# Attention layers 1 and 2: a new order of stages on TensorE, ScalarE and VectorE

## The diff under test

On TensorE the U2 products of a group (`times_u2`) move one pass later and to just behind the first mix; `turn_x1` and `times_u1` move towards the end of the pass, and the denominators move down as well: in layer 1 behind the second projection, in layer 2 behind the second product with the next layer's weights. On ScalarE `take_u` and `take_root` come one pass later, the root stands near the start of a pass, and a one-element exponential (`ready_exp`) follows it, so that both function tables are loaded there; the exponentials stand before the rows that are taken; `norm` comes one pass later and before the last `take_rows`. On VectorE `residual` moves behind `shift`, and `coefficients` comes one pass later.

```diff
--- before.py
+++ after.py
@@ -878,6 +878,7 @@
         w = [sb(f"w{c}", [P, 2, H, R]) for c in two]
         al = [sb(f"al{c}", [P, 2, H, R]) for c in two]
         rden = sb("rden", [P, H, R])
+        warm = sb("warm", [P, 1])
         msg, own = ([sb(f"{s}{c}", [P, R, P]) for c in two] for s in ("msg", "own"))
         hT = [sb(f"hT{b}", [P, G * P]) for b in lanes]
         r = [sb(f"r{c}", [P, R, WROW]) for c in two]
@@ -1099,28 +1100,30 @@
 
                 def slot(j, k):
                     at_lap(lambda n, k, j: mix(n, k, j, 0), j, k, 3)
+                    for u in groups:
+                        at_lap(lambda n, k, j: times_u2(n, k, j, u), j, k, 1)
+                    at_lap(turn_q, j, k, 1)
                     if first:
                         at_lap(lambda n, k, j: turn_in(n, k, j, 0), j, k)
-                    for u in groups:
-                        at_lap(lambda n, k, j: turn_x1(n, k, j, u), j, k)
-                    at_lap(turn_q, j, k, 1)
+                    at_lap(lambda n, k, j: mix(n, k, j, 1), j, k, 3)
+                    at_lap(turn_peak, j, k, 1)
                     if first:
                         at_lap(lambda n, k, j: project(n, k, j, 0), j, k)
-                    at_lap(lambda n, k, j: mix(n, k, j, 1), j, k, 3)
-                    if first:
                         at_lap(lambda n, k, j: turn_in(n, k, j, 1), j, k)
-                    at_lap(turn_peak, j, k, 1)
-                    for u in groups:
-                        at_lap(lambda n, k, j: times_u1(n, k, j, u), j, k)
                     at_lap(lambda n, k, j: multiply(n, k, j, 0), j, k, 3)
                     if not first:
                         at_lap(spread_logits, j, k)
-                    at_lap(denominators, j, k, 1)
+                    for u in groups:
+                        at_lap(lambda n, k, j: turn_x1(n, k, j, u), j, k)
                     if first:
                         at_lap(lambda n, k, j: project(n, k, j, 1), j, k)
-                    at_lap(lambda n, k, j: multiply(n, k, j, 1), j, k, 3)
+                        at_lap(denominators, j, k, 1)
+                        at_lap(lambda n, k, j: multiply(n, k, j, 1), j, k, 3)
+                    else:
+                        at_lap(lambda n, k, j: multiply(n, k, j, 1), j, k, 3)
+                        at_lap(denominators, j, k, 1)
                     for u in groups:
-                        at_lap(lambda n, k, j: times_u2(n, k, j, u), j, k)
+                        at_lap(lambda n, k, j: times_u1(n, k, j, u), j, k)
 
                 laps(pe, slot, 3)
 
@@ -1178,6 +1181,10 @@
                     act.wait_ge(var, n * many + (u + 1))
                     nc.scalar.activation(rstd[c][u][:, 0, :], aggr[c][u][:, :, 1], ACT.Sqrt, bias=K["eps"][:, :]).then_inc(root, 1)
 
+                def ready_exp(n, k, j):
+
+                    nc.scalar.activation(warm[:, :], K["eps"][:, :], ACT.Exp)
+
                 def norm(n, k, j, u):
                     i, c = k % LAP, k % 2
                     act.wait_ge(coefs, n * many + (u + 1))
@@ -1187,27 +1194,28 @@
                     ins.then_inc(fin_done, 1)
 
                 def slot(j, k):
+                    for u in groups:
+                        at_lap(lambda n, k, j: take_u(n, k, j, u), j, k, 1)
                     at_lap(lambda n, k, j: rectify(n, k, j, 0), j, k, 3)
+                    for u in groups:
+                        at_lap(lambda n, k, j: take_root(n, k, j, u), j, k, 2)
+                    if groups:
+                        at_lap(ready_exp, j, k, 1)
                     if first:
                         at_lap(lambda n, k, j: take_dT(n, k, j, 0), j, k)
+                    at_lap(lambda n, k, j: rectify(n, k, j, 1), j, k, 3)
+                    if first:
+                        at_lap(lambda n, k, j: take_projections(n, k, j, 0), j, k)
+                        at_lap(lambda n, k, j: take_dT(n, k, j, 1), j, k)
+                    at_lap(exponentials, j, k, 1)
+                    at_lap(lambda n, k, j: take_rows(n, k, j, 0), j, k, 3)
                     for u in groups:
                         at_lap(lambda n, k, j: take_x1(n, k, j, u), j, k)
                     if first:
-                        at_lap(lambda n, k, j: take_projections(n, k, j, 0), j, k)
-                    at_lap(lambda n, k, j: rectify(n, k, j, 1), j, k, 3)
-                    if first:
-                        at_lap(lambda n, k, j: take_dT(n, k, j, 1), j, k)
-                    for u in groups:
-                        at_lap(lambda n, k, j: take_u(n, k, j, u), j, k)
-                    at_lap(lambda n, k, j: take_rows(n, k, j, 0), j, k, 3)
-                    at_lap(exponentials, j, k, 1)
-                    if first:
                         at_lap(lambda n, k, j: take_projections(n, k, j, 1), j, k)
                     for u in groups:
-                        at_lap(lambda n, k, j: take_root(n, k, j, u), j, k, 1)
+                        at_lap(lambda n, k, j: norm(n, k, j, u), j, k, 3)
                     at_lap(lambda n, k, j: take_rows(n, k, j, 1), j, k, 3)
-                    for u in groups:
-                        at_lap(lambda n, k, j: norm(n, k, j, u), j, k, 2)
 
                 laps(act, slot, 3)
 
@@ -1309,16 +1317,16 @@
                     v.drain().then_inc(coefs, 1)
 
                 def slot(j, k):
-                    for u in groups:
-                        at_lap(lambda n, k, j: residual(n, k, j, u), j, k, 1)
                     at_lap(logits, j, k, 1)
                     at_lap(divide, j, k, 2)
                     at_lap(peaks, j, k, 1)
                     at_lap(build_same, j, k)
                     at_lap(shift, j, k, 1)
+                    for u in groups:
+                        at_lap(lambda n, k, j: residual(n, k, j, u), j, k, 1)
                     at_lap(weigh, j, k, 2)
                     for u in groups:
-                        at_lap(lambda n, k, j: coefficients(n, k, j, u), j, k, 1)
+                        at_lap(lambda n, k, j: coefficients(n, k, j, u), j, k, 2)
 
                 nc.vector.memset(q[:, :], 0.0)
                 nc.vector.memset(peak[:, :], 0.0)
```

## The computation

```python
def gat_conv(x, src, dst, n, W, att_src, att_dst, bias, concat):
    H, C = att_src.shape
    xp = (x @ W).reshape(n, H, C)
    a_src = jnp.einsum('nhc,hc->nh', xp, att_src)
    a_dst = jnp.einsum('nhc,hc->nh', xp, att_dst)
    e = jax.nn.leaky_relu(a_src[src] + a_dst[dst], NEG_SLOPE)
    m = jax.ops.segment_max(e, dst, num_segments=n)
    ex = jnp.exp(e - m[dst])
    s = jax.ops.segment_sum(ex, dst, num_segments=n)
    alpha = ex / s[dst]
    out = jax.ops.segment_sum(xp[src] * alpha[:, :, None], dst, num_segments=n)
    out = out.reshape(n, H * C) if concat else out.mean(axis=1)
    return out + bias
...
h = jax.nn.relu(gat_conv(x, src, dst, n, W1, as1, ad1, b1, True))
h = jax.nn.relu(gat_conv(h, src, dst, n, W2, as2, ad2, b2, True))
return gat_conv(h, src, dst, n, W3, as3, ad3, b3, False)
...
upd_in = jnp.concatenate([h, agg], axis=1)
return jax.nn.relu(upd_in @ U1 + c1) @ U2 + c2
```

## Baseline

| what | value |
| --- | --- |
| median of 3 runs | 5697.44 us (5697.18 to 5703.08) |
| the profiled execution | 5700.36 us, span 5698.6 us |
| busy share: PE, PEld | 77%, 66% |
| busy share: DVE, ACT, POOL | 58%, 47%, 55% |
| mean granted TensorE clock | 0.881 |

### One profiled run, no edit

One profiled execution on the slowest core, in us unless ns is written; L12 is line 12 of the kernel. 1 busy time (PEld: TensorE's weight loads), 2 busy tenths in 40 slices (PEclk: granted clock), 3 DMA queues, 4 the chain that ended last, 5 costly groups with the idle time before them and its releaser, 6 DMA issues. The chain is left out here.

```text
span 5698.6 us, 106568 instructions
## 1 busy us (share of the span) xinstructions
PE 4392.6 (77%) x29107; PEld 3754.2 (66%) x29392; DVE 3278.5 (58%) x12098; ACT 2684.9 (47%) x5352; POOL 3109.7 (55%) x3164
## 2 busy tenths in 40 slices
PE   4689999948777777488888455554999979888886
PEld 3588899947777776477777443333999965444443
DVE  4356666634444443455555477777777756555654
ACT  2356666625555554245554354442666643333332
POOL 1467777763333331444444276642666647777776
PEclk9799999968888888588888777786999989999998
DMA  7999977734444443355565387772656643323331
GB/s 105 180 289 316 306 226 227 223 114 134 122 130 133 128 127 99 107 166 160 162 170 158 93 242 222 219 212 82 192 185 189 185 130 104 95 92 95 95 96 61
DMA packets 871008, 907.96 MB, mean 159 GB/s; under 512 B 193677, under 2 KB 601301, under 8 KB 870720
## 3 DMA queue, kind: packets, MB, share of 16 engines
q1 hardware_dynamic: 681776, 746.88, 43.6%
q0 software_dynamic: 88576, 156.29, 10.5%
q10 hardware_dynamic: 100368, 1.61, 1.6%
HBM read 482.26 MB, written 430.59 MB: 160 GB/s over the span
## 5 line engine op out<-in xcount | busy, mean ns | idle before, releaser
L946 POOL DMA_INDIRECT a_src<-table,k_src_i x392 | 372.8, 951 | 611.5 <-DVEq L1292 503.9
L1882 POOL TENSOR_TENSOR c_z<-c_sd,c_al 128x512 f32<-128x512 f32 x392 | 437.7, 1149 | 358.6 <-DVEq L1980 176.9
L946 POOL DMA_INDIRECT a_src<-table,k_gsrc_t_i x392 | 373.3, 952 | 435.1 <-DVEq L1292 325.1
L606 POOL DMA_INDIRECT d_xd<-in_x,k_dst_i x392 | 373.0, 952 | 319.2 <-issue 128.9
L1549 POOL DMA_INDIRECT w_src<-table,k_gsrc_i x392 | 374.8, 956 | 192.0 <-issue 101.5
L2152 POOL DMA_INDIRECT out_rows<-e_fin,k_first_i x392 | 387.3, 988 | 125.2 <-issue 118.8
L611 POOL DMA_INDIRECT table<-k_slot,k_mapped_i x392 | 383.0, 977 | 126.8 <-issue 126.8
L2145 POOL DMA_INDIRECT e_src<-table,k_gsrc_i x392 | 384.2, 980 | 119.5 <-issue 118.3
L1904 PE MATMUL c_pm<-k_W,c_zT 128*128 128x128 f32 x3136 | 413.7, 275 | 0.0
L1904 PEld LDWEIGHTS c_pm<-k_W,c_zT 128*128 128x128 f32 x3136 | 380.8, 192 | 0.0
L1942 ACT ACTIVATE c_zT<-c_pz 128x512 f32<-128x512 f32 x392 | 233.7, 596 | 268.9 <-PE c_pz L1895 268.9
(11 more groups left out here) (455 smaller groups left out, 12280.9 us busy)
## 6 DMA issues: line engine op xcount, KB each, us to landing
table<-d_r SPq DMA_DIRECT2D x196, 288.0 KB
table<-a_r SPq DMA_DIRECT2D x98, 576.0 KB, 4.1
table<-d_r SPq DMA_DIRECT2D x196, 272.0 KB
d_xin<-in_x SPq DMA_DIRECT2D x196, 256.0 KB
table<-d_x SPq DMA_DIRECT2D x196, 256.0 KB
a_ids<-edge_dst_row SPq DMA_DIRECT2D x98, 512.0 KB, 6.0
w_own<-table SPq DMA_DIRECT2D x98, 288.0 KB
a_dst<-table SPq DMA_DIRECT2D x49, 544.0 KB
```

The source lines that it names most:

```text
L606: g.indirect_dma_start(xd[i][:, t, :], None, A["x"][:, :], bass.IndirectOffsetOnAxis(ap=K["dst_i"][:, n * MG + t:n * MG + t + 1], axis=0)) ...
L946: g.indirect_dma_start(S[i][:, t, :], None, rows[:, :], bass.IndirectOffsetOnAxis(ap=idx[:, col:col + 1], axis=0)).then_inc(arrived[i], 16)
L1882: nc.gpsimd.tensor_tensor(z[b][t][:, :, :], sd[i][:, t, :].unsqueeze(1).to_broadcast([P, H, P]), al[b][:, t, :].unsqueeze(2).to_broadcast( ...
```

## Measured

Run time went up by 0.56%.

The changed kernel took 5736.01 us (median of 5 runs, 5723.49 to 5742.79) against 5701.33 us of the kernel before (5 runs beside it). The ratio is 1.0056, with a 95% interval of 1.0045 to 1.0068: slower by a little over half a per cent, where I had forecast 5440 us.

A forecast was written before the change was run, and what follows sets the result against it. TensorE was taken to bound both layers, with waits filling the rest of each pass. 49 x 4.0 + 49 x 1.9 = 289 us gained, less some 30 us, gave 5440 us from 5701.33, range 5350 to 5570.

The forecast's parts named there:

- TensorE bounds, and waits within the pass are the loss: Both layers: matmul time is 159 and 169 us of 200, at clocks 0.81 and 0.86; the rest of a pass is waiting.
- 2.34 us stop: TensorE stands 2.34 us in a pass until the exponential, delayed by its table load, has come.
- The need that I worked out for full clock: A pass at full TensorE clock would need 13.8 us in layer 1 and 12.1 us in layer 2.
- the table load: The change takes the exponential's table load off the path on which TensorE stands 2.34 us.
- I allow 2 to 3.5 us a pass for waits and for a clock that is not whole: Allowance over full-clock passes, with the ids' load issued about when its pass begins: about 17.3 and 14.8 us a pass.
- the ids' 6.0 us: On SyncE, the load of the ids, 1.8 us behind the store of normalised rows, needs 6.0 us to land.
- The way to the other side that I named: Ids landing after 10 us, not 6: layer 2 passes some 18.5 us, layer 1 unchanged, near 5790 us; slower had 0.08.
- The 30 us that I took off the gain for starts and ends: Some 30 us taken off the 289 us gain of both layers, for starts, ends and denser transfers.

## Review

### Why the prediction was wrong

**The main cause.** The change finishes the normalised rows one pass later. SyncE issues its transfers in order and stands at the store of these rows, so the loads of the next pass go out only when that pass begins. The own rows (the rows of the edges' targets, with which a pass starts) take a median of 8.1 us to land, TensorE waits for them (6.1 us a pass in layer 1, a mean over 44 passes), and everything up to the next normalisation hangs on that wait. With SyncE's order alone edited, so that the loads no longer stand behind that store, the kernel took 5277.39 us, a ratio of 0.9192 to the kernel before; the change as made has 1.0056. Between the two lie 8.6% of the time, some 490 us; the passes of the two kernels differ by 492 us.

**Right: TensorE bounds, and waits within the pass are the loss.** I took it from TensorE's busy share, from its clock of 0.81 and 0.86, and from its 2.34 us stop. That stop belongs to layer 1: in layer 2 TensorE waited for the exponentials 32.5 us in 47 passes, 0.7 us each. With the loads freed (the run of 5277.39 us) the new order runs passes of 15.96 and 12.45 us instead of 21.07 and 17.06, and TensorE is busy 89% and 98%. The need that I worked out for full clock, 13.8 and 12.1 us, fits layer 2 and is 2.2 us under layer 1, where waits and a clock of 0.95 remain.

**Half right: the table load.** I named first that the load of the exponential's table leaves the path, since the change loads it early through a one-element exponential. The 2.34 us wait behind it did go. But with the normalisation put back one pass, the kernel took 5265.85 us without that exponential and 5280.23 us with it, ratios to the kernel before (0.9172 and 0.918) whose intervals overlap. The new order of the stages was enough; which of its moves counts is not shown.

The Trainium skill's page "ScalarE: Activation LUTs", section "What ACT_TABLE_LOAD costs", gives 1283 ns for a load, and the trace agrees (1283 ns at all 49 loads ahead of the exponentials of layer 1 in the kernel before). It adds a drain of about 1380 ns, which is not seen here: in the kernel without the one-element exponential a load of 1.28 us starts at 1710.79 us, and its exponential at 1712.09.

**Wrong, and the step that failed: "I allow 2 to 3.5 us a pass for waits and for a clock that is not whole".** I had seen the cause, that the load of the ids (the targets' numbers) would be issued about when its pass begins, and sized it as a small wait laid on top of a pass that TensorE's matmuls at full clock would fill, 13.8 us in layer 1 and 12.1 in layer 2. Measured, what comes on top is 8.4 us (22.19 less 13.8) and 4.4 us (16.49 less 12.1). Of it the late loads are 6.23 and 4.03 us a pass, which went when they were freed. Three things were off:

- The late load does not add to a pass, it closes a round. In one pass of layer 1 the parts are 2.19 us from store to load, 7.71 to the first transpose, 10.88 to the next normalisation and 1.86 to the next store, 22.64 us together. My sum never followed the path from the load's landing back to the store.
- I took the ids' 6.0 us as the landing. The own rows, issued 0.8 us behind them, are what the first products of a layer 1 pass need, and they took 8.1 us (median). Before, it was 6.7.
- A stop of this size lowers the clock of the work on TensorE that follows: in layer 1 the granted clock is 0.80 with the loads late and 0.95 with them freed, and the projections behind the stop take 1.66 us instead of 1.19. The kernel before, with SyncE's store made one pass earlier, shows how far that goes: a wait of 7.95 us, a clock of 0.72, and 14.3% more time.

The way to the other side that I named, a load landing after 10 us, was the right mechanism, at a landing time that was not even needed. That it would end near 5790 us, not far from the 5736.01 measured, is luck: it had layer 1 unchanged and layer 2 at 18.5 us a pass, and measured were 22.19 us in layer 1, 1.1 more than before, and 16.49 in layer 2, 0.6 less. The 30 us that I took off the gain for starts and ends have nothing to stand for either, since the passes alone make up what the two spans differ by. The old order had slack there: with the store moved on SyncE in the kernel before, so that its loads went further ahead, nothing changed (ratio 0.9993), which is why they showed in no wait.

On ordering, the Trainium skill's page "DMA: Bandwidth & Descriptors", section "Anatomy of one DMA — SWDGE (gpsimd) path", says that a semaphore wait happens on the issuing sequencer before the transfer is dispatched. The section treats transfers that GpSimd issues; for SyncE the trace agrees. From 1300 to 2000 us its queue waits for nothing but the normalisation (31 stops), and in one pass of layer 1 the load of the ids goes out 1.39 us behind the store, the own rows 0.80 us behind that.

Left open: why the own rows take 8.1 us and no longer 6.7 in layer 1 was not tried. As they need 8.1 us in the freed kernel too, it does not decide the outcome.

### What to carry to other kernels

When a stage moves to a later pass, follow its result to the queue that stores it and ask what is issued behind that store: an in-order queue turns a late result into late loads. Then add up the whole round, from the issue of the load through its landing and the engines back to the wait on the queue, and compare the sum with the pass that the engines could do; if it is longer, it is the pass. The cure may be in the queue's order alone, and a wait that shows nowhere in the old trace is no sign that it has slack to spare.

### What the runs showed of the hardware

One changed number in SyncE's order, with all compute instructions and all bytes the same, made the kernel before 14.3% slower, and of that not all is waiting: the granted clock of TensorE fell from 0.81 to 0.72 in layer 1. In the other direction, with the changed kernel's waits for its loads gone, it rose from 0.80 and 0.85 to 0.95 and 0.97 in the two layers, so that removing a stop pays twice. Around one such stop, the granted clock was 1.00 ahead of it (1703.0 to 1706.2 us), 0.50 in the 4.1 us behind a wait of 5.66 us, and 1.00 again from 1720.9 us on.
